# Queries of a second attention stored 64 wide, read by diagonal pairs of 64x64 array tiles

## The edit

`qst` loses the axis of the zero blocks: for a pair and a group it is 128x64, head a in rows 64a to 64a+63. Each pair is transposed as two 64x64 transposes, one in each diagonal quarter of the array, so both heads land in the same columns and one copy of all 128 partitions takes them. Each matmul of `m` and of its mask is now two of 64 rows and 64 output partitions. The two memsets of zeros are gone. The list of items and its banks are the same.

```diff
--- before.py
+++ after.py
@@ -305,7 +305,7 @@
         logs = sb("logs", [P, NG, NV])
         pad = sb("pad", [P, NG, PADS], BF16)
         kst = sb("kst", [P, PAIRS, T], BF16)
-        qst = sb("qst", [P, PAIRS, NG, 2, 2, R], BF16)
+        qst = sb("qst", [P, PAIRS, NG, 2, R], BF16)
         vg = sb("vg", [P, NT, PAIRS, 32])
         mx = sb("mx", [P, NG, PAIRS])
         pt = sb("pt", [P, NPT, 2, 4, P])
@@ -356,7 +356,6 @@
         const_step = sem("const_step")
         const_ready = sem("const_ready")
         pads_clear = sem("pads_clear")
-        queries_clear = sem("queries_clear")
         values_clear = sem("values_clear")
         lower_ready = sem("lower_ready")
         nqk_ready = sem("nqk_ready")
@@ -534,26 +533,22 @@
 
         def stack(g):
 
-            return qst[:, :, g].rearrange("p n h a i -> p n (h a i)")
+            return qst[:, :, g].rearrange("p n h i -> p n (h i)")
+
+        def half_rows(a):
+            return slice(SLOT * a, SLOT * a + SLOT)
 
         def take_queries(eng, copy, g):
             eng.wait_ge(qT_done, g + 1)
-            eng.wait_ge(queries_clear, 2)
-            t4 = bank_of("qT", g).bitcast(BF16).rearrange("p (n x) -> p n x", n=PAIRS)
-            for a in range(2):
-                rr = slice(SLOT * a, SLOT * a + SLOT)
-                ins = copy(stack(g)[rr, :, SLOT * a:SLOT * a + SLOT], t4[rr, :, SLOT * a:SLOT * a + SLOT])
-            ins.then_inc(side_signal("takeQ", g), 1)
+            t4 = bank_of("qT", g).bitcast(BF16)[:, 0:PAIRS * SLOT].rearrange("p (n x) -> p n x", n=PAIRS)
+            copy(stack(g), t4).then_inc(side_signal("takeQ", g), 1)
 
         def take_queries2(eng, copy, n):
 
             g, quad = FOURS[n]
             eng.wait_ge(qT2_done, n + 1)
-            t5 = bank_of("qT2", n).bitcast(BF16)[:, 0:CH].rearrange("p (n a h i) -> p n a h i", n=4, h=2, a=2)
-            for a in range(2):
-                rr = slice(SLOT * a, SLOT * a + SLOT)
-                ins = copy(qst[rr, 4 * quad:4 * quad + 4, g, :, a, :], t5[rr, :, a])
-            ins.then_inc(side_signal("takeQ2", n), 1)
+            t5 = bank_of("qT2", n).bitcast(BF16)[:, 0:4 * SLOT].rearrange("p (n x) -> p n x", n=4)
+            copy(stack(g)[:, 4 * quad:4 * quad + 4, :], t5).then_inc(side_signal("takeQ2", n), 1)
 
         @block.sync
         def _(sp):
@@ -811,10 +806,6 @@
         def _(dve):
             v = nc.vector
             v.memset(idle[:].bitcast(F32), 0.0).then_inc(idle_ready, 1)
-
-            for a in range(2):
-                blocks = qst[SLOT * (1 - a):SLOT * (2 - a)].rearrange("p n g h a i -> p (n g) (h a i)")
-                v.memset(blocks[:, :, SLOT * a:SLOT * a + SLOT].bitcast(F32), 0.0).then_inc(queries_clear, 1)
             v.memset(vo[:, :, D:D + 1], 1.0).then_inc(ones_ready, 1)
             for what, n in ORDER:
                 if what == "ln":
@@ -1071,6 +1062,14 @@
 
             def turn(dst, src):
                 return nc.tensor.transpose(dst, src, ident[:])
+
+            def turn_queries(bank, g, pairs):
+
+                for i, p in enumerate(pairs):
+                    for a in range(2):
+                        rr, at = half_rows(a), AT[2] + SLOT * (2 * p + a)
+                        last = nc.tensor.transpose(bank.bitcast(BF16)[rr, i * SLOT:(i + 1) * SLOT], pad[rr, g, at:at + SLOT], identb[rr, rr])
+                return last
 
 
             read = {"xT": xT_ready, "q": q_ready, "vo": vo_ready,
@@ -1191,23 +1190,24 @@
                     for h in range(2):
                         last = mm(bank_of(what, n)[:, h * P:(h + 1) * P], zTs[:, n % 2, h * (P + 2 * R):h * (P + 2 * R) + P], W("wv"), start=True, stop=True)
                     last.then_inc(v_done, 1)
-                elif what in ("keyT", "qT"):
-                    g, i, done = (n // 2, n % 2, keyT_done) if what == "keyT" else (n, 2, qT_done)
+                elif what == "keyT":
+                    g, i = divmod(n, 2)
                     bb = bank_of(what, n).bitcast(BF16)
                     wait_sides(pe, "lo", g)
                     pe.wait_ge(more_ready, g + 1)
                     wait_sides(pe, "moreh", g)
                     for p in range(PAIRS):
                         last = nc.tensor.transpose(bb[:, p * P:(p + 1) * P], pad[:, g, AT[i] + 2 * SLOT * p:AT[i] + 2 * SLOT * (p + 1)], identb[:])
-                    last.then_inc(done, 1)
+                    last.then_inc(keyT_done, 1)
+                elif what == "qT":
+                    wait_sides(pe, "lo", n)
+                    pe.wait_ge(more_ready, n + 1)
+                    wait_sides(pe, "moreh", n)
+                    turn_queries(bank_of(what, n), n, range(PAIRS)).then_inc(qT_done, 1)
                 elif what == "qT2":
                     g, quad = FOURS[n]
-                    bb = bank_of(what, n).bitcast(BF16)
                     pe.wait_ge(most_step, MOST * (n + 1))
-                    for i in range(4):
-                        p = 4 * quad + i
-                        last = nc.tensor.transpose(bb[:, i * P:(i + 1) * P], pad[:, g, AT[2] + 2 * SLOT * p:AT[2] + 2 * SLOT * (p + 1)], identb[:])
-                    last.then_inc(qT2_done, 1)
+                    turn_queries(bank_of(what, n), g, range(4 * quad, 4 * quad + 4)).then_inc(qT2_done, 1)
                 elif what == "m":
                     g, p, np_, keys = MUNITS[n]
                     both = two(what, n, 2 * CH)
@@ -1216,13 +1216,13 @@
                     if n == 0:
                         pe.wait_ge(place_in, 16)
                     for i in range(np_):
-                        ql = stack(g)[:, p + i, :]
                         for k0 in range(0, keys, CH):
                             wdt = min(CH, keys - k0)
                             at, diag = i * keys + k0, k0 + wdt == keys
-                            last = mm(both[:, at:at + wdt], ql, kst[:, p + i, k0:k0 + wdt], start=True, stop=not diag)
-                            if diag:
-                                last = mm(both[:, at + wdt - 2 * P:at + wdt], identb[:], mask_q, start=False, stop=True)
+                            for rr in (half_rows(0), half_rows(1)):
+                                last = mm(both[rr, at:at + wdt], stack(g)[rr, p + i, :], kst[rr, p + i, k0:k0 + wdt], start=True, stop=not diag)
+                            for rr in (half_rows(0), half_rows(1)) if diag else ():
+                                last = mm(both[rr, at + wdt - 2 * P:at + wdt], identb[rr, rr], mask_q[rr], start=False, stop=True)
                     last.then_inc(m_scored, 1)
                 elif what == "s2":
                     hf, quad, kb, c0, wdt, diag, _, _ = STEPS[n]
@@ -1235,7 +1235,7 @@
                         p = 4 * quad + i
                         for a in range(2):
                             rr = slice(SLOT * a, SLOT * a + SLOT)
-                            ql = qst[rr, p].rearrange("p g h a i -> p (g h) a i")[:, at:at + half // R, a, :]
+                            ql = qst[rr, p].rearrange("p g h i -> p (g h) i")[:, at:at + half // R, :]
                             last = mm(banks[:, a, i, 0:half], kst[rr, p, kb * P:(kb + 1) * P], ql, start=(i == 0), stop=not diag, skip_group_check=True)
                     if diag:
```

## What the kernel has to compute

```python
x = x + top8_attention(layernorm(x))           # scores, top 8 kept, softmax, Wo
y = layernorm(x)
z = rms(y, n1_w)
q = rms(heads(z @ wq.T), qn_w)                 # 16 heads x 8
k = rms(heads(z @ wk.T), kn_w); v = heads(z @ wv.T)
scores = where(causal, q @ k.T * 8**-0.5, -inf)
x2 = y + concat(softmax(scores) @ v) @ wo.T
x = x + x2 + moe(rms(x2, n2_w))                # 4 experts, 2 kept by softmax of the gate
```

## Where the time went without the edit

| | us |
|---|---|
| time, median of 3 (lowest, highest) | 104.03 (103.98, 104.16) |
| span of the profiled execution, slowest core | 102.3 |
| spans of the 8 cores | 101.4 to 102.3 |
| busy: TensorE, VectorE, ScalarE | 94.6, 84.9, 70.2 |

### One profiled run, no edit

One profiled execution on the slowest core, in us unless ns is written; L12 is line 12 of the kernel. 1 busy time (PEld: TensorE's weight loads), 2 busy tenths in 40 slices (PEclk: granted clock), 3 DMA queues, 4 the chain that ended last, 5 costly groups with the idle time before them and its releaser, 6 DMA issues.

```text
span 102.3 us, 3003 instructions; the slowest of 8 cores (101.4 to 102.3 us)
## 1 busy us (share of the span) xinstructions
PE 94.6 (92%) x1122; PEld 72.0 (70%) x1122; DVE 84.9 (83%) x264; ACT 70.2 (69%) x156; POOL 33.0 (32%) x98
## 2 busy tenths in 40 slices
PE   6998999999899988888979999999999999999990
PEld 6995855567799987746853575444446778999990
DVE  4576999999999999999999989999943532868871
ACT  1324683370998999996699597437789999885450
POOL 6154189835250681653444410011005020020000
PEclk9999999999999999999999999999999999999999
DMA  2929987000000000000000000000000000000000
GB/s 47 227 66 269 271 308 282 10 0 0 13 0 6 16 0 13 0 0 6 0 3 0 0 6 0 0 6 0 0 6 0 0 6 10 0 0 0 6 29 26
DMA packets 2383, 4.18 MB, mean 41 GB/s; under 512 B 320, under 2 KB 1856, under 8 KB 2368
## 3 DMA queue, kind: packets, MB, share of 16 engines
q1 hardware_dynamic: 1936, 3.64, 12.1%
q10 hardware_dynamic: 432, 0.34, 1.3%
HBM read 3.72 MB, written 0.13 MB: 38 GB/s over the span
## 4 chain that ended last, share of the span: by engine, by line
PE 52%; DVE 28%; ACT 9%; issue 7%; DVEq 0%
PE ps L1287 9%; PE ps L1254 9%; PE ps L1223 5%; PE ps L1239 5%; PE ps L1117 5%; PE ps L1155 4%; DVE mx L911 3%; PE ps L1297 3%; DVE repl L839 3%; PE ps L1073 3%; ACT pt L785 3%; DVE psel L847 3%; DVE m L833 2%; DVE tmp L495 2%; DVE qst L545 2%
## 5 line engine op out<-in xcount | busy, mean ns | idle before, releaser
L911 DVE TENSOR_REDUCE mx<-ps 128x1 f32<-128x768 f32 (+3 forms) x22 | 23.9, 1118 | 1.4 <-PE ps L1225 1.3
L785 ACT ACTIVATE pt<-ps 128x512 f32<-128x512 f32 (+3 forms) x30 | 19.3, 684 | 4.2 <-PE ps L1244 3.0
L1223 PE MATMUL ps<-kst,qst 128*128 128x512 bf16 (+1 forms) x48 | 13.2, 346 | 1.4 <-DVE qst L545 0.5
L1254 PE MATMUL ps<-pt,vg 128*32 128x128 f32 (+3 forms) x240 | 11.4, 301 | 0.0
L727 ACT ACTIVATE prob<-ps,negm 128x128 f32<-128x128 f32 (+7 forms) x8 | 5.8, 742 | 6.3 <-DVE repl L839 6.3
L1239 PEld LDWEIGHTS ps<-qst,kst 64*128 64x128 bf16 x240 | 5.4, 94 | 6.0 <-DVE mx L911 2.1
L1155 PE MATMUL ps<-xT,qT 128*128 128x512 f32 (+3 forms) x24 | 9.1, 501 | 0.5 <-ACT qT L714 0.4
L1170 PEld LDWEIGHTS ps<-vo,pselT 128*128 128x128 f32 x72 | 8.6, 191 | 1.0 <-issue 0.6
L1170 PE MATMUL ps<-vo,pselT 128*128 128x129 f32 x72 | 9.2, 277 | 0.0
L652 POOL CAST pad<-mx 128x8 bf16<-128x8 f32 x8 | 2.0, 251 | 21.1 <-DVE mx L911 21.1
L1239 PE MATMUL ps<-qst,kst 64*128 64x64 bf16 (+3 forms) x240 | 8.2, 196 | 0.3
(11 more groups left out here) (169 smaller groups left out, 221.4 us busy)
## 6 DMA issues: line engine op xcount, KB each, us to landing
w<-in_wts SPq DMA_DIRECT2D x1, 1024.0 KB, 11.6
w<-in_wts SPq DMA_DIRECT2D x1, 962.0 KB, 9.6
xq<-in_xp SPq DMA_DIRECT2D x1, 640.0 KB, 7.0
xs<-in_x SPq DMA_DIRECT2D x2, 128.0 KB, 3.4
xs<-in_x SPq DMA_DIRECT2D x1, 256.0 KB, 5.7
cst<-in_place SPq DMA_DIRECT2D x1, 160.0 KB, 9.5
w<-in_wqkvo ACTq DMA_DIRECT2D x1, 132.0 KB, 3.1
w<-in_wqkvo ACTq DMA_DIRECT2D x1, 128.0 KB, 4.1
```

The costliest lines, as they stand in the source:

```text
L785: nc.scalar.activation(pt[:, n % NPT, :, :, 0:wdt], two("s2", n, 2 * CH).rearrange("p (a n q) -> p a n q", a=2, n=4)[:, :, :, 0:wdt], ACT. ...
L911: v.tensor_reduce(mx[:, g, p:p + np_], two("m", n, np_ * keys).rearrange("p (n k) -> p n k", n=np_), AX_X, ALU.max, negate=True).then_inc( ...
L1223: last = mm(both[:, at:at + wdt], ql, kst[:, p + i, k0:k0 + wdt], start=True, stop=not diag)
L1254: last = mm(bank[32 * i:32 * i + 32, :, at:at + half], vg[:, kb, 4 * quad + i, :], pt[:, n % NPT, :, i, 0:half], start=first, stop=final)
```

## Forecast, written ahead of the run

It took copies and reductions to bound 41 to 57 us, TensorE from 62 us on; copies (0.8, 0.7, 0.5) and transposes (about 0.6) made 2.6 us at best, taken as 2.0: 102.0 us, range 100.9 to 103.6.

## Timing with the edit

The kernel now needs 1.5% less time.

The kernel after takes 102.41 us (median of 4, 102.22 to 102.50) beside 104.00 us (median of 4, 103.88 to 104.16): ratio 0.9845, 95% interval 0.9831 to 0.9859, a gain of 1.6 us. The spans of the cores go from 101.4 to 102.3 us to 100.0 to 100.4 us, at a granted clock of 1.000 on seven cores and 0.996 on one.

The account below looks back on a forecast made before the run.

Parts of the forecast that it names:

- Copies, one for two: Query copies, one of 128 rows instead of two of 64: each lasts as long as one half, 2.0 us on the path.
- The first two copies on VectorE: takeQ.0 and takeQ.1, first query copies on the path: one copy instead of two gives back 0.42 us each, 0.8 together.
- The first two of the second set: takeQ2.0 and takeQ2.1, second query copies on ScalarE: one instead of two gives back 0.37 us each, 0.7 together.
- All other copies together: takeQ.2, takeQ2.2 and takeQ.3: about half of what they save counts on the path, 0.5 us.
- Clearing memsets: Two memsets of 0.91 us each, run before the first input has landed: removing them counts for nothing.
- Pairs of 64x64 tiles overlap: TensorE: diagonal pairs run at the same time, so scores and masks for the maximum cost what they did.
- the way to the other side: Diagonal tiles don't overlap: 14 maximum units after 62 us take 0.43 to 0.54 us more each, about 108 us; slower 0.11.
- Shorter transposes: TensorE query transposes as 64-column pairs: 0.22 us less per qT, 0.11 per qT2, about 0.6 us where TensorE binds.
- The sum: All gains on copies and transposes added along the query path: 2.6 us at best.
- The cut: The best gain of 2.6 us lowered to 2.0 because other engines close some waits (reductions at L911, key copies).

## Looking back

### Why the prediction was right in direction and too high in size

The main cause of the measured outcome is that each copy of queries is one instruction instead of two. With the copies alone put back in two, and everything else as changed, the kernel took 104.11 us, as long as before (104.00; ratio 1.002, interval 0.9993 to 1.0047), against 102.41 us.

- Copies, one for two. The prediction took one copy of 128 partitions to last as long as one of 64; it does (0.41 us on VectorE, 0.37 us on ScalarE). It counted 2.0 us on the path; counted from the first copy of queries, 1.5 us is measured. The first two copies on VectorE were put at 0.8 us and gave 0.74. The first two of the second set, on ScalarE, were put at 0.7 us and gave 0.38 at the first scores: once ScalarE was done earlier, those scores waited 0.34 us for a VectorE reduction that frees their bank. All other copies together were put at 0.5 us and gave about 0.4; VectorE waits 0.43, 0.32 and 0.20 us for TensorE behind them. The mechanism was right, its size was put a third too high (2.0 for 1.5).
- Clearing memsets, put at nothing. They took 0.91 us each at the very start, before the input landed. Up to the first copy of queries, 41.34 us before and 41.33 after, nothing was gained.
- Pairs of 64x64 tiles overlap. They do: a pair of 512 columns takes 0.22 us, as one full matmul did. So the way to the other side, about 108 us if the pairs ran one after the other, did not come. It counted 14 units of scores for the maximum after 62 us; VectorE's timeline before has 12 reductions from there on. With 12 (eight at 0.54 us, four at 0.43) and the copies' 2.0 us taken off it is 108 us all the same.
- Shorter transposes, put at about 0.6 us in the stretch from 62 us on, which the prediction held to be bound by TensorE. The transposes did shrink about as forecast: sixteen more 64x64 ones in a row cost 0.23 us where eight full ones took 0.44. But this step failed, and for three reasons. First, at the prediction's own price of 0.11 us each, only four second transposes stand after 62 us, 0.44 us; the rest of the 0.6 is a transpose at 60 us. Second, a change between full tiles and pairs costs TensorE 0.10 to 0.12 us, which the prediction had not counted at all. With the pairs alone, and the transposes still full, the kernel took 104.60 us, 0.6 more than before; with the 64x64 transposes as well, but all copies in two, it took 104.11 us, as long as before. So TensorE's part of the change comes to nothing that can be measured. Third, the stretch from 62 to 70 us isn't bound by TensorE: leaving 0.77 us of mask matmuls out of it took the kernel before from 103.98 to 103.94 us, no difference. The chain of waits went through TensorE there, and TensorE was busy 13.7 of the 14 us up to 76, but VectorE was busy 12.9, and its reductions stood without a gap up to 75 us. That an engine busy for a whole stretch bounds it, if the chain runs through it, does not hold where a second engine is as full: the chain follows one of the two and doesn't say that the other has room.
- The sum. 2.6 us at best, cut to 2.0 for waits that other engines close; measured 1.6. The cut named the right reason for the copies and was too small: TensorE's 0.6 us was all of it missing, and 0.5 us of the copies. That 102.0 us came near 102.41 owes something to luck, as the cut was one round number for waits that were not worked out, and it happened to cover the whole of TensorE's term.

### What to carry to other kernels

Where two halves of the partitions are evacuated one after the other, lay them out so that one instruction takes both: here that alone was worth 1.6 us, because the copies stood on engines that set the pace. When small array tiles come in, look at their neighbours in the order of work: each change of tile cost 0.10 to 0.12 us, so making only some of a run of matmuls small (the masks alone) lost 3.8 us, while making the scores and the transposes next to them small too lost nothing. Before a saving on an engine is counted, look for a gapless row of work on another engine in the same stretch.

### What the hardware showed that was not expected

- The change of tile above, 0.10 to 0.12 us each way between 128x128 and 64x64, seen with the scores and masks as pairs and with the masks alone as pairs; in the kernel after, a full-size transpose starts 0.125 us after the last 64x64 one, where pairs start 0.03 us apart. It was there in the kernel before, too: four full transposes were followed by the 64x128 scores after 0.32 us (52.58 to 52.90), and by full transposes after 0.22 us (50.75 to 50.97).
- Cores of one run begin their work unequally. The kernel warms TensorE with 48 matmuls on zeros, which stand ahead of the first transposes. On the slowest core before, the last 18 of them took 1.94 us, on three others 1.17 us. The first 30 take 3.38 us and start 107 ns apart, where matmuls of 128 columns later start 55 ns apart, though the granted clock of this stretch reads 1.00, the 2.4 GHz level. The first transpose started between 5.94 and 6.92 us before and between 6.08 and 6.47 us after. That scatter goes straight into the slowest core's time: the two slowest cores before started their first transpose at 6.92 and 6.84 us, the last one after at 6.47, so about 0.4 of the 1.9 us between the two profiled spans is the luck of the start. What ends the slow pace, no run here shows.
